# A gated layer whose scores are three products of rounded parts, with queries rotated in two halves

## The edit

In the gated layer the rotated queries and keys are each split into a high part (rounded to fp32r) and a low part (the rest): ScalarE copies the high queries, GpSimd subtracts for the low ones, and VectorE makes both parts of the keys. Each score product becomes three products of the parts. The queries are projected, rotated and split in two halves of two heads each, with a signal for each half. The gate product waits for the first logarithm of the norm for its first two heads and for the second one for the other two. In the softmax layers the moments of batch rows 1 and 2 are gathered at the end of the layer before, that of row 3 one slot sooner than any was, and the Newton steps of the roots run three slots sooner. Two output products of softmax layers without the full form move between slots 4, 12 and 13, and one weight slot from 20 to 22.

```diff
-    for n, k in (("pq", 1), ("pk", 1), ("pg", 1), ("rq", 1), ("rk", 1), ("dex", 2), ("dsel", 1), ("ps", 3), ("mm", 3),
+    for n, k in (("pq", 2), ("pk", 1), ("pg", 1), ("rq", 2), ("qh", 2), ("qu", 2), ("rk", 2), ("dex", 2), ("dsel", 1), ("ps", 3), ("mm", 3),
...
-WEIGHT_SLOTS = {20: 0, 32: 1, 49: 2, 66: 3}
+WEIGHT_SLOTS = {22: 0, 32: 1, 49: 2, 66: 3}
...
-        12: [("m", b, 2)] + [("r", b - 1, 0)] * c["full"],
-        13: [("r", b - 1, k) for k in range(2) if k == int(c["full"]) or (k and b == BATCH)],
+        12: [("m", b, 2), ("r", b - 1, 0)],
+        13: [("r", b - 1, 1)] * (c["full"] or b == BATCH),
...
+            E.link(pool.memset(ones, 1.0))
+            pool.tensor_copy(ones_r, ones).then_inc(S["onesr"], 1)
...
+            def query_low(step):
+                E.to(L, step)
+                for j in range(2):
+                    E.need("qh", j + 1)
+                    at = slice(j * 512, (j + 1) * 512)
+                    E.sig(pool.tensor_tensor(lql[:, at], lq[:, at], f32(lqh[:, at]), ALU.subtract), "qu")
...
-                        weights(g, step - (3 if g else 2), "pq", 1, 3)
+                        weights(g, step - (3 if g else 2), "pq", 2, 3)
                     if g == GROUPS - 1 and b > 1:
                         straight("b2a", 2 * b - 3, 2 * b - 2)
+                    query_low(step)
                     if step:
...
+                def query_high(step, j):
+                    E.to(l, step)
+                    E.need("rq", j + 1)
+                    at = slice(j * 512, (j + 1) * 512)
+                    E.sig(act.activation(lqh[:, at], lq[:, at], ACT.Copy), "qh")
+
+                def norm_exp(step):
+                    E.to(l, step)
                     for c in range(TT):
                         E.need("lnb", c + 1)
                         E.sig(act.activation(lrs[:, c * 512:(c + 1) * 512], lrs[:, c * 512:(c + 1) * 512], ACT.Exp, scale=-0.5), "rs")
...
+                        query_high(g * BATCH + b, 0)
+                        if b or not first_group:
+                            norm_exp(g * BATCH + (b - 1))
+                        query_high(g * BATCH + b, 1)
                         if b or not first_group:
                             his(g * BATCH + (b - 1))
...
+            def gather(l, nb):
+
+                if nb:
+                    E.to(l - 1, nb)
+                    E.need("res", 2)
+                else:
+                    E.to(l, 1)
+                    E.need("res", 0)
+                for t in range(TT):
+                    ins = dve.bn_stats(stats[:, t, :], x[:, 2 * nb + t, :])
+                E.link(ins)
+                for t in range(TT):
+                    ins = dve.bn_aggr(amv[:, max(nb - 1, 0), t, :], stats[:, t, :])
...
+                    if b == BATCH - 1 and l < len(LAYERS) - 1 and LAYERS[l + 1] in SOFTMAX:
+                        gather(l + 1, 1)
+                        gather(l + 1, 2)
+                        E.to(l, b)
                     add_res(b, (2 * pair_of(l, b), 2 * pair_of(l, b) + 1), 0.5)
...
-                gathers = {-4: 1, -3: 2, -2: 3, 45: 0}
+                gathers = {-5: 3, 45: 0}
...
-                        gather(gathers[slot])
-                    if -1 <= slot < 3 or 46 <= slot < 50:
-                        roots(3 if slot < 3 else 1, (slot + 1) % 47 % 4)
+                        gather(l, gathers[slot])
+                    if -4 <= slot < 0 or 46 <= slot < 50:
+                        roots(3 if slot < 0 else 1, (slot + 4) % 50)
...
-                    def rope(dst, src, n):
+                    def rope(dst, src, n, tmp):
 
                         cosv, sinv = lrope[:, 0:1, :], lrope[:, 1:2, :]
-                        dv, tv = (z.rearrange("p (h t) -> p h t", t=SEQ) for z in (dst, ltmp[:, 0:n * SEQ]))
+                        dv, tv = (z.rearrange("p (h t) -> p h t", t=SEQ) for z in (dst, tmp))
...
-                        E.need("pq", 1)
-                        E.sig(rope(lq, PS[:, 0:2, :].rearrange("p a (h t) -> p (a h) t", t=SEQ), GH), "rq")
+                        for j in range(2):
+                            E.need("pq", j + 1)
+                            at = slice(j * 512, (j + 1) * 512)
+                            E.sig(rope(lq[:, at], PS[:, j, :].rearrange("p (h t) -> p h t", t=SEQ), 2, ltmp[:, at]), "rq")
 
                     def keys(b):
                         E.to(l, g * BATCH + b)
                         E.need("pk", 1)
-                        E.need("rq", 1)
-                        ins = rope(lk, PS[:, 2:3, 0:SEQ], 1)
+                        E.link(rope(lk, PS[:, 2:3, 0:SEQ], 1, lv))
+                        for t in range(TT):
+                            ins = dve.tensor_copy(lkh[t], lk[:, t * P:(t + 1) * P])
+                        E.link(ins)
+                        for t in range(TT):
+                            ins = dve.tensor_tensor(lkl[:, t * P:(t + 1) * P], lk[:, t * P:(t + 1) * P], f32(lkh[t]), ALU.subtract)
+                        E.sig(ins, "rk", 1 if g % 2 == 0 else 2)
                         if g % 2 == 0:
-                            E.link(ins)
                             both = PS[:, 5, :].rearrange("p (t a d) -> p a t d", t=TT, a=2)
                             dve.tensor_copy(lv.rearrange("p (t d) -> p t d", t=TT), both[:, 0])
-                            ins = dve.tensor_copy(lvs[:, b, :].rearrange("p (t d) -> p t d", t=TT), both[:, 1])
-                        E.sig(ins, "rk")
+                            E.sig(dve.tensor_copy(lvs[:, b, :].rearrange("p (t d) -> p t d", t=TT), both[:, 1]), "rk")
...
-                        wide(0, wq1[g % 2], b, range(3))
+                        E.sig(wide(0, wq1[g % 2], b, range(2)), "pq")
+                        wide(0, wq1[g % 2], b, range(2, 3))
...
+                        E.need("lnb", -1)
+                        wide(3, wg1, b, range(2))
+                        E.to(l, g * BATCH + b)
                         E.need("lnb", 0)
-                        E.sig(wide(3, wg1, b), "pg")
+                        E.sig(wide(3, wg1, b, range(2, GH)), "pg")
 
                     def scores(b):
                         E.to(l, g * BATCH + b)
                         E.need("rk", 1)
                         E.need("mm", 0)
-                        q4 = lq.rearrange("p (h t) -> p h t", t=SEQ)
+                        E.need("qh", 2)
+                        qh4, ql4 = (q.rearrange("p (h t) -> p h t", t=SEQ) for q in (lqh, lql))
                         for j, (bank, kt, qt) in enumerate(((0, 0, 0), (1, 1, 1), (5, 0, 1))):
-                            E.sig(pe.matmul(PS[:, bank, :].rearrange("p (h i) -> p h i", h=GH), lk[:, kt * P:(kt + 1) * P],
-                                            q4[:, :, qt * P:(qt + 1) * P], start=True, stop=True), "ps")
+                            dst = PS[:, bank, :].rearrange("p (h i) -> p h i", h=GH)
+                            at = slice(qt * P, (qt + 1) * P)
+                            if j == 2:
+                                E.need("rk", 2)
+                            pe.matmul(dst, lkh[kt], qh4[:, :, at], start=True, stop=False)
+                            pe.matmul(dst, lkl[:, kt * P:(kt + 1) * P], qh4[:, :, at], start=False, stop=False)
+                            E.need("qu", 2)
+                            E.sig(pe.matmul(dst, lkh[kt], ql4[:, :, at], start=False, stop=True), "ps")
...
```

More of the change, by code:

```diff
@@ L248, in build @@
         S = {n: sem("s_" + n) for n in [*INCS, *(
-            "x_first x_in ident consts facs pads cload u8load l1load wload0 wload1 wprep0 wprep1 wdq wdqT wdqE idx dtr winS tri sp1 spa gin gmm gready gtT gstore osto "
+            "x_first x_in ident consts facs pads cload u8load l1load wload0 wload1 wprep0 wprep1 wdq wdqT wdqE idx dtr winS tri onesr sp1 spa gin gmm gready gtT gstore osto "
             "poolc dvec actc pec").split()]}
@@ L336, in build @@
                 sql = sq_low_t[:, :]
+        with nc.sbuf_tensor("q_low", [P, 1024], F32R) as q_low_t:
+            lql = q_low_t[:, :]
+        with nc.sbuf_tensor("q_high_room", [P, 1024], F32):
+            with nc.sbuf_tensor("q_high", [P, 1024], F32R) as q_high_t:
+                lqh = q_high_t[:, :]
+        with nc.sbuf_tensor("k_low_room", [P, 8192], F32):
+            with nc.sbuf_tensor("k_low", [P, 256], F32R) as k_low_t:
+                lkl = k_low_t[:, :]
+        with nc.sbuf_tensor("k_high_room", [P, 9216], F32):
+            with nc.sbuf_tensor("k_high", [P, P], F32R) as k_high_t:
+                k_high = k_high_t[:, :]
         with nc.sbuf_tensor("sq_high_room", [P, 7168], F32):
@@ L390, in build @@
         lsq, ones_r = lM[:, 0:1024], mrow[:, 0:P]
+        lkh = (mrow[:, P:2 * P], k_high)
         lrope = take(512).rearrange("p (c t) -> p c t", c=2)
@@ L866, in _ @@
                 newton(4, n)
+            E.link(pool.memset(ones, 1.0))
+            pool.tensor_copy(ones_r, ones).then_inc(S["onesr"], 1)
             straight("b2f")
             L = 4
```

(13 more changed lines are left out.)

## What the kernel has to compute

```python
q = _apply_rope((hidden_states @ Wq.T).reshape(B, L, 32, 128), cos, sin)
k = _apply_rope((hidden_states @ Wk.T).reshape(B, L, 8, 128), cos, sin)
v = (hidden_states @ Wv.T).reshape(B, L, 8, 128)
k = jnp.repeat(k, H // KVH, axis=2); v = jnp.repeat(v, H // KVH, axis=2)
dt = jax.nn.softplus(hidden_states @ Win.T + dt_bias)
...                                             # G: running sum of dt * A in chunks of 128
scores = jnp.einsum('bhnid,bhnjd->bhnij', qc, kc)
decay = jnp.where(causal, jnp.exp(G[..., :, None] - G[..., None, :]), 0.0)
y_intra = jnp.einsum('bhnij,bhnjd->bhnid', scores * decay, xc)
...                                             # y_inter: the state handed from chunk to chunk
y = y / rms * gnorm_w
gate = (hidden_states @ Wg.T).reshape(B, L, H, D)
y = y * (gate * jax.nn.sigmoid(gate))
return y.reshape(B, L, H * D) @ Wo.T
```

## Where the time went without the edit

| | before |
|---|---|
| median of 3 runs | 2043.77 us (2039.29 to 2043.8) |
| the profiled execution's own time | 2047.71 us |
| its span | 2045.9 us |
| mean granted TensorE clock | 0.952 of full speed |
| busy share of the span | TensorE 92%, weight loads 75%, VectorE 65%, ScalarE 52%, GpSimd 39% |
| TensorE's share of the chain that ended last | 74% |

### Profiler output for the unedited kernel

How to read it: one execution, slowest core, us unless ns; L and a number is a source line. 1 busy time by engine, 2 the same in 40 slices (tenths; PEclk the granted TensorE clock), 3 DMA queues, 4 the chain that set the end, 5 groups by cost and what they waited for, 6 DMA issues and landing times.

```text
span 2045.9 us, 37716 instructions
## 1 busy us (share of the span) xinstructions
PE 1888.4 (92%) x14840; PEld 1525.4 (75%) x14840; DVE 1334.2 (65%) x2554; ACT 1070.9 (52%) x1912; POOL 805.4 (39%) x1080
## 2 busy tenths in 40 slices
PE   5789987899999999999999999988999979899997
PEld 5667765887888878788888888766777757677775
DVE  6676782655677777778777776655656635766753
ACT  3434552644666656666666566632555534244543
POOL 6799992741243433443343425474000335000001
PEclk8978998988999999999999999999999989899999
DMA  3100000201121211211121111011000111000001
GB/s 113 32 2 2 3 3 8 73 11 34 42 63 52 62 43 52 63 52 63 47 66 54 52 58 57 21 60 54 2 2 2 42 33 42 1 3 2 3 3 42
DMA packets 45679, 72.49 MB, mean 35 GB/s; under 512 B 4768, under 2 KB 14112, under 8 KB 45504
## 3 DMA queue, kind: packets, MB, share of 16 engines
q1 hardware_dynamic: 35248, 52.05, 8.1%
q10 hardware_dynamic: 9776, 17.44, 3.0%
q0 software_dynamic: 480, 0.60, 0.1%
HBM read 67.44 MB, written 2.23 MB: 34 GB/s over the span
## 4 chain that ended last, share of the span: by engine, by line
PE 74%; DVE 8%; ACT 7%; issue 5%; POOL 3%; DMA 1%; ACTq 1%; POOLq 0%; DVEq 0%; SPq 0%
PE PS L1747 44%; PE PS L2133 4%; PE PS L2009 4%; PE PS L1897 4%; PE PS L1971 3%; PE PS L1953 3%; ACT fa L1186 2%; PE PS L1991 2%; DVE small L1411 1%; PE PS L2144 1%; PE PS L2147 1%; PE PS L2145 1%; PE PS L1763 1%; PE PS L1919 1%; ACT fa L1168 1%
## 5 line engine op out<-in xcount | busy, mean ns | idle before, releaser
L1747 PE MATMUL PS<-wC,xT 128*128 128x256 f32 (+2 forms) x1776 | 301.9, 325 | 10.1 <-DVE xT L1521 5.0
L1055 ACT ACTIVATE fa<-PS 128x384 f32<-128x384 f32 (+1 forms) x384 | 181.5, 526 | 229.4 <-PE PS L1974 227.8
L1747 PEld LDWEIGHTS PS<-wC,xT 128*128 128x128 f32 x1776 | 257.5, 198 | 35.2 <-issue 12.1
L1411 DVE TENSOR_REDUCE small<-PS 128x3 f32<-128x384 f32 (+1 forms) x384 | 213.3, 598 | 68.3 <-PE PS L1953 66.2
L1747 PE MATMUL PS<-wC 128*128 128x512 f32 x768 | 192.5, 406 | 0.0
L674 POOL CAST wC<-stage 128x512 fp32r<-128x512 f32 x94 | 62.0, 659 | 292.4 <-PE PS L1747 230.7
L1747 PEld LDWEIGHTS PS<-wC 128*128 128x128 f32 x768 | 144.2, 188 | 43.8 <-issue 13.6
L886 POOL TENSOR_TENSOR wC<-fa,wC 128x512 fp32r<-128x512 f32 x64 | 89.5, 1418 | 190.7 <-ACT wC L1177 190.7
L1747 PE MATMUL PS<-xT,wC 128*128 128x256 f32 x1152 | 148.6, 288 | 4.1 <-ACT fa L1168 4.1
L1747 PE MATMUL PS<-rt,wC 128*128 128x256 f32 x1152 | 147.2, 286 | 4.9 <-ACT fa L1168 4.9
L799 POOL TENSOR_SCALAR small<-small 128x2 f32<-128x2 f32 x34 | 7.6, 224 | 364.5 <-DVE small L1305 320.7
(11 more groups left out here) (279 smaller groups left out, 3999.8 us busy)
## 6 DMA issues: line engine op xcount, KB each, us to landing
fa<-scratch_G ACTq DMA_DIRECT2D x66, 256.0 KB, 4.2
stage<-in_w_l1a_q SPq DMA_DIRECT2D x32, 256.0 KB, 3.3
stage<-in_w_l1a_g SPq DMA_DIRECT2D x32, 256.0 KB, 2.9
stage<-in_w_l1a_o SPq DMA_DIRECT2D x32, 256.0 KB, 3.3
stage<-in_w_l1a_kv SPq DMA_DIRECT2D x17, 256.0 KB, 3.3
stage<-in_w_l2a SPq DMA_DIRECT2D x12, 256.0 KB, 2.7
stage<-in_w_l3a SPq DMA_DIRECT2D x12, 256.0 KB, 2.7
x<-in_x SPq DMA_DIRECT2D x4, 512.0 KB, 9.9
```

Source lines behind the costliest of these rows:

```text
L1055: E.sig(act.activation(V.pt[:, 2 * (i % 2) + j, 0:cols], PS[:, j, 0:cols], ACT.Exp, scale=c["scale"]), "pt")
L1411: E.sig(dve.tensor_reduce(nm[:, o_ % 2, 0:n, h:h + 1].rearrange("p t h -> p (t h)"), PS[:, 2 + j, 0:384 if c["causal"] else 512].rearrange ...
L1747: ins = pe.matmul(dst, a, b_, start=(i == 0 and not begun), stop=(i == len(terms) - 1), skip_group_check=True)
```

## Timing with the edit

Slower: a run takes 1.9% more time than it did.

| | before | after |
|---|---|---|
| median | 2043.78 us of 4 runs (2039.29 to 2046.26) | 2081.35 us of 4 runs (2080.68 to 2082.57) |
| ratio | | 1.0186, 95% interval 1.017 to 1.0202: slower |
| span of the profiled execution | 2045.9 us | 2079.3 us |
| mean granted TensorE clock | 0.952 | 0.95 |
| busy: TensorE, VectorE, GpSimd | 1888.4, 1334.2, 805.4 us | 1884.7, 1435.8, 898.3 us |

The 31 steps run from the start of one step's last value product to that of the next. The layer has 32 steps; the first is left out because it also holds the layer's start. The 31 hold 29.7 of the 33.4 us by which the span grew. TensorE is busy almost as long as before in the whole span, so the time went into waiting.

What follows compares the result with a forecast made beforehand. The prediction took TensorE to bound the time in the gated layer. Its terms, 16.7 + 9.0 - 3.0 + 5.0 = 27.7 us less, gave 2016 us, range 2003 to 2032.

Steps and rivals of the forecast that it cites:

- The products of parts save TensorE 16.7 us: Gated layer scores: nine products of rounded parts, 2.06 us, replace fp32 products of 2.58 us; 0.52 us less in each of 32 steps.
- The finer wait of the gates for the logarithm saves 9.0 us: Odd groups of the gated layer: the gate product's first half starts after the first logarithm, removing 9.0 us of waits in 16 places.
- I give 3 us back for steps where they are late: Gated layer: low queries should be ready about when the 5.99 us gate product ends; 3 us allowed for late steps.
- GpSimd's idle 6.25 us as room for the new work: Gated layer: GpSimd sat idle 6.25 us before the subtractions of the rests; two subtractions of about 1.36 us were added per step.
- The start of the softmax layers gives 5 us: TensorE waits there 12.0 us in three places for VectorE; moment instructions and Newton steps leave that chain, saving an estimated 5 us.
- The strongest way to the other side, 2064 us: Gated layer: scores wait for rotation, copy and GpSimd subtraction, which also delays output rests; 1.5 us in 32 steps, 48 us.

## Looking back

### Why the prediction was wrong

The forecast was 2016 us, faster by 27.7 us. Measured were 2081.35 us, slower by 37.6. The main cause: the change gives GpSimd two subtractions a step, which make the low parts of the queries, at the time when VectorE ends the rotation of the keys and makes the key parts, with five small instructions on SBUF operands alone. The two engines do not run such instructions side by side here: the last addition of the rotation, 0.42 us when alone, takes 1.24 us in the mean, and the first key copy, 0.23 us when alone, takes over 0.6 us in 18 of 32 steps and up to 1.21 us. The keys come late, and TensorE waits for them 32.9 us in 26 places. With the low queries alone left out, and the high ones put in their place so that TensorE's work stayed the same, the kernel took 2026.85 us, 54.5 us less than changed, and these waits were 5.3 us. The figures for 31 steps below are for all steps of the gated layer but the first.

- **The products of parts save TensorE 16.7 us: right.** The forecast took nine products at 0.228 us against six records in 2.58 us. In the last 31 steps the sum of TensorE's time without stalls went from 802.6 to 786.7 us, 15.9 us less, where 31 times the forecast 0.52 us a step is 16.1. (A stall here is a distance between starts of TensorE instructions above what that form usually has.) The Trainium skill, FP8 and Floating Point Precision, section TensorE Precision Notes, says that true fp32 takes four passes through the array. The trace about agrees: an fp32 product of 512 columns in this trace is two records of 0.43 us from start to start, together 3.8 times the 0.228 us of one rounded product.
- **The finer wait of the gates for the logarithm saves 9.0 us: about right.** The waits for the logarithm fell from 9.0 to 0.9 us in the changed kernel. With fp32 scores and no parts at all they fell to 2.3 us, and the 31 steps took 11.3 us less than before; there the waits for VectorE's later values fell by 2.5 us too, so not all of the 11.3 us is the finer wait's.
- **"I give 3 us back for steps where they are late": this step failed.** It looked at the low queries, which GpSimd makes, and they were not late: TensorE waits 0.8 us for them, once. What was late were the low keys, which VectorE makes, a wait that the forecast put at nothing. The four instructions for the key parts, 0.23, 0.22, 0.29 and 0.29 us when alone, would have fitted: with the low queries made only after the keys, no wait for the keys is left. All stalls of TensorE in the 31 steps rose from 18.8 to 64.5 us; 45.7 us of loss less 15.9 us of gain is, but for rounding, the 29.7 us by which the steps grew. A row of before showed the effect and was not read as such: in one step the last addition of the key rotation took 1.45 us beside GpSimd, where it takes 0.42 us alone.
- **GpSimd's idle 6.25 us as room for the new work: this was the reasoning behind it, and it was wrong.** Idle time of GpSimd was not free, because VectorE needed the same time. The two low-query subtractions filled that gap and pushed the subtraction for the normed rows behind them. In the worst steps four GpSimd instructions in a row faced the five of VectorE's.
- **The start of the softmax layers gives 5 us: not borne out.** The wait named there is 12.2 us after and 12.0 before. With the softmax part alone undone it is 13.3 us and the kernel took 2083.48 us, 2.1 us more than changed, which is within the noise of the two. A gain of up to 5 us is not excluded, but the wait that it was to come from did not shrink. What that wait hangs on stays open.
- **The strongest way to the other side, 2064 us: the right kind, the wrong link.** It named the queries' rotation, copy and GpSimd's subtraction in a row, at 1.5 us a step. With a wait added that makes this row the last to end (low queries only after the keys) the kernel took 2081.55 us, so that link can cost as much; in the kernel as changed it did not.
- **Not foreseen: the first step.** ScalarE makes the high queries behind its decay exponentials, which in the first step wait for the rows to be loaded and masked. TensorE waits 7.1 us there, once, where before it waited 3.1 us for VectorE. From the last exponential of the first softmax layer to the last value product of the first step it is 160.4 us before, 166.5 us after, and 161.3 us with fp32 scores and no parts.

Both ways of taking half of the pair away bring the time down. The query parts made on fp32 scores, without key parts, cost 10.6 us (2044.22 against 2033.58 us); the key parts and products of parts without the low queries end at 2026.85 us, below the kernel with no parts at all. Only together do they lose 47.8 us against that kernel.

In the changed kernel's trace 59 of the 60 stretched instructions of the key path end at a fixed distance (0.08 to 0.29 us, by kind) behind the end of a GpSimd instruction, so they waited for it to end. The Trainium skill, SBUF — State Buffer, section SBUF: two separate sides, states the mechanism: VectorE and GpSimd share one port pair as an exclusive lock, held for a whole instruction, and VectorE needs it for a copy in a 2-port mode or, against a GpSimd instruction that reads SBUF, for two SBUF inputs. The traces agree: the copies between SBUF tiles and the additions of two SBUF tiles were stretched to the end of GpSimd's instruction, and instructions with one PSUM input were not (0.41 to 0.43 us throughout for 256 columns). That the copies run in a 2-port mode is the section's condition; no view here shows the mode. As an estimate by that section, each of the four key instructions and the last addition could wait for one GpSimd instruction of 1.3 us at worst.

In the 31 steps the kernel without low queries is 47.0 us shorter than the changed one. Of these, 31.1 us lie between the start of the value products and the first score product, where the keys are waited for, 13.6 us between the first score product and the first output product, and 2.3 us in the output products. What stays open is how the last two divide between the waiting of the two engines for each other and GpSimd's mere lateness with the subtraction for the normed rows, which the output products read. The idle waits of the output products fell from 6.4 to 1.4 us.

### What to carry to other kernels

Before giving GpSimd work in its idle time, list what VectorE does in the same microseconds: in these traces instructions of VectorE that touch only SBUF, copies and two-input ones, do not overlap with it, while those with a PSUM input do. Many small SBUF instructions are the worst case, since each can lose one whole GpSimd instruction whatever its own size: 0.23 us became 1.20 us. Moving GpSimd's work a little later is no cure by itself: with the low queries made only after the keys, the kernel took 2081.55 us, as TensorE then waited 42.9 us for the low queries.

### What the runs showed of the hardware

- VectorE and GpSimd take turns instruction by instruction when both have SBUF-only work queued: in one step of the changed kernel, beside four GpSimd instructions in 5.2 us, VectorE ended four, of 1.20 to 1.45 us each, which alone take 0.22 to 0.43 us.
- A VectorE instruction held up so ends at a fixed distance behind GpSimd's: 0.28 us for a 128x256 addition, 0.08 us for a 128x128 copy, 0.15 us for a 128x128 subtraction.
- GpSimd is stretched as well, from 1.27 to as much as 1.79 us for a low-query subtraction, where VectorE's products for the norm or the weight splitting stand against it.
- A VectorE copy from PSUM is free of this: with the low queries made after the keys it takes 0.42 us in the middle of a GpSimd subtraction, where a copy of weights from SBUF right behind it takes 1.07 us, and without GpSimd beside it 0.41 us.
